# Second recurrence: one tanh for two gates, second expert layer three steps behind, and a plan for rare VectorE pieces

### What does this kernel compute?

```python
def _L2_cond_ref(x, Wk, Wr, c0, h0):
    x_proj = jnp.einsum('bli,ig->blg', x, Wk)
    def step(carry, xp_t):
        c, h = carry
        gates = xp_t + h @ Wr
        f, o, g = jnp.split(gates, 3, axis=-1)
        sf = jax.nn.sigmoid(f)
        c_new = c * sf + (1.0 - sf) * jnp.tanh(g)
        h_new = jax.nn.sigmoid(o) * jnp.tanh(c_new)
        return ((c_new, h_new), h_new)
...
def _L3_cond_ref(context_c, time_cond, ...):
...
    for e in range(E):
        h = jax.nn.gelu(context_c @ ew1[e] + eb1[e], approximate=True)
        y = h @ ew2[e] + eb2[e]
        out = out + w_be[:, e][:, None, None] * mask[e][None, :, None] * y
    shared = jax.nn.gelu(context_c @ sw1 + sb1, approximate=True) @ sw2 + sb2
    return out + shared
...
x = x + _L0_cond_ref(cond_1024, x, ...)
x = x + _L1_cond_ref(x, cond_1024, ...)
x = x + _L2_cond_ref(x, Wk, Wr, cond_1024, cond_1024)
x = x + _L3_cond_ref(x, cond_1024, ...)
```

### What does the change do?

- f and g of a step go through one tanh instruction with 64 output elements a partition (f's into slot 2 of `cell_mul` and an unused slot in front, g's into slot 1 of `cell_mul` and slot 3 of `cell_add`), written through a hand-made access pattern. The scan's constants change with it (`cell_mul` slots 0 and 3 are 0 and -1, `cell_add` slot 0 is 1), and `cell_add` slots 1 and 2 hold the cell with the factor -0.5.
- `down` of a step's blocks runs three steps later, not two; `Gh` and `Gl` have three buffers. At t = T two steps' blocks are done, and then it is two behind again.
- In the first step of a tile `down` is issued ahead of `up`. The four products that add x to the shared network's result are spread over its blocks f = 0, 2, 4, 6.
- `plan` gives each finished row and each half of a tile sum a step whose number modulo 8 is not 0, 1 or 6, one piece a step, where one is free within the limit.

```diff
--- before.py
+++ after.py
@@ -121,10 +121,10 @@
         late = early[:, :, :].rearrange("p i n -> p (i n)").bitcast(F32)
 
         G = late[:, 0:2 * MAX_BLOCKS * TC].rearrange("p (c j n) -> p c j n", c=2, n=TC)
-        Gh, Gl = (late[:, a * MAX_BLOCKS * TC:(a + 1) * MAX_BLOCKS * TC].bitcast(F16)
-                  .rearrange("p (c j n) -> p c j n", c=2, n=TC) for a in (2, 3))
-        x3_parts = late[:, 4 * MAX_BLOCKS * TC:4 * MAX_BLOCKS * TC + 2 * K * TC].bitcast(F16)\
+        Gh, Gl = (late[:, a * MAX_BLOCKS * TC // 2:(a + 3) * MAX_BLOCKS * TC // 2].bitcast(F16)
+                  .rearrange("p (c j n) -> p c j n", c=3, n=TC) for a in (4, 7))
+        x3_parts = late[:, 5 * MAX_BLOCKS * TC:5 * MAX_BLOCKS * TC + 2 * K * TC].bitcast(F16)\
             .rearrange("p (i h k n) -> p i h k n", i=2, h=2, k=K)
 
         Sh, Sl = sb("Sh", [P, SPLIT], F16), sb("Sl", [P, SPLIT], F16)
@@ -151,8 +151,14 @@
 
 
 
-        cell_mul, cell_add, cells = (stage[:, 0, n * 4 * K * B:(n + 1) * 4 * K * B].rearrange("p (j s) -> p j s", s=4)
-                                     for n in range(3))
+        CELL = 4 * K * B
+        cell_void, cell_mul, cell_add, cells = (stage[:, 0, n * CELL:(n + 1) * CELL].rearrange("p (j s) -> p j s", s=4)
+                                                for n in range(4))
+        cell_gates = bass.AP(cell_void.tensor, cell_void.offset,
+                             [cell_void.ap[0], [4, K * B], [CELL + 1, 2], [CELL + 2, 2]])
         fg_sum, o_sum = sb("fg_sum", [P, 2 * K, B]), sb("o_sum", [P, K, B])
         hs32, hs16 = temp(4 * K * B).rearrange("p (i j s) -> p i j s", i=2, s=2), sb("hs16", [P, K * B, 2], F16)
         h32 = stage[:, 1, 0:CH * K * B].rearrange("p (k n) -> p k n", k=K)
@@ -328,9 +334,36 @@
 
         ups = lambda t: max(0, min(t, LAST_UP) - FIRST_UP + 1)
 
+        def downs_at(t):
+            behind = [t - 3] if t < T else [T - 3, T - 2] if t == T else [t - 2]
+            return [s for s in behind if s >= FIRST_UP]
         def finished_at(t):
 
-            return [(q, m) for q, m, f in blocks_at(t - 3) if f == FC - 1]
+            return [(q, m) for s in downs_at(t - 1) for q, m, f in blocks_at(s) if f == FC - 1]
+        last_down = lambda t: ups(max(downs_at(t), default=0))
+        def plan():
+            free = {t for t in range(T) if t % CH not in (0, 1, 6)}
+            rows, sums = {}, {}
+            for n, (i, a, z) in enumerate(SUMS):
+                for k in range(K) if i < N_TILES - 1 else ():
+                    place = next(s for s in range((i + 1) * TS + 2, T) if s in free)
+                    free.discard(place)
+                    sums[place] = (n, k)
+            for t in range(FIRST_UP, LAST_UP + 4):
+                for q, m in finished_at(t):
+                    place = next((s for s in range(t, min(t + 3, T)) if s in free), t)
+                    free.discard(place)
+                    rows.setdefault(place, []).append((q, m, t))
+            return rows, sums
+        ROWS_AT, SUMS_AT = plan()
 
         def after(engine, signal, count):
 
@@ -485,14 +518,13 @@
 
                 acc = bank[5 + q % 2][:, 0:D]
                 for n, (part, w) in enumerate(((Gh, E2h), (Gh, E2l), (Gl, E2h))):
-                    last = nc.tensor.matmul(acc, part[:, t % 2, j, :], w[:, m, f * D:(f + 1) * D],
+                    last = nc.tensor.matmul(acc, part[:, t % 3, j, :], w[:, m, f * D:(f + 1) * D],
                                             start=f == 0 and n == 0, stop=False, skip_group_check=True)
-                if m == 0 and f == 0:
-                    for k in range(K):
-                        for h in range(2):
-                            last = nc.tensor.matmul(acc[:, k * P:(k + 1) * P], x[:, h, k, :], I64[:, :],
-                                                    start=False, stop=False, skip_group_check=True)
+                if m == 0 and f % 2 == 0:
+                    k, h = divmod(f // 2, 2)
+                    last = nc.tensor.matmul(acc[:, k * P:(k + 1) * P], x[:, h, k, :], I64[:, :],
+                                            start=False, stop=False, skip_group_check=True)
                 return last
 
             def step3_up(t):
@@ -508,12 +540,12 @@
 
             def step3_down(t):
 
-                if t > FIRST_UP + 1:
-                    pe.wait_ge(gl_ready, ups(t - 2))
-                    for j, (q, m, f) in enumerate(blocks_at(t - 2)):
+                for s in downs_at(t):
+                    pe.wait_ge(gl_ready, ups(s))
+                    for j, (q, m, f) in enumerate(blocks_at(s)):
                         if f == 0:
                             after(pe, y_ready, q - 1)
-                        last = down(t - 2, j, q, m, f, x3_of(t - 2))
+                        last = down(s, j, q, m, f, x3_of(s))
                     last.then_inc(down_done, 1)
 
             def time_products():
@@ -543,8 +575,12 @@
                 if t == TS:
                     time_products()
                 if t >= FIRST_UP:
+                    first = (t - FIRST_UP) % TS == 0
+                    if first:
+                        step3_down(t)
                     step3_up(t)
-                    step3_down(t)
+                    if not first:
+                        step3_down(t)
             for t in range(T, LAST_UP + 3):
                 if t == T + ROUTED:
                     token_weights()
@@ -655,15 +691,15 @@
             def step2(t):
                 c, u = chunk_at(t)
                 act.wait_ge(fg_ready, t + 1)
-                gates = fg_sum[:, :, :].rearrange("p (g m) b -> p g (m b)", g=2)
-                nc.scalar.activation(cell_add[:, :, 0::3], gates[:, 1, :, None].broadcast_to([P, K * B, 2]), ACT.Tanh,
-                                     scale=UNSCALE / 4)
-                nc.scalar.activation(cell_mul[:, :, 2], gates[:, 0], ACT.Tanh, scale=UNSCALE / 4).then_inc(fg_tanh, 1)
+                gates = fg_sum[:, :, :].rearrange("p (g m) b -> p (m b) g", g=2)
+                nc.scalar.activation(cell_gates, gates[:, :, :, None].broadcast_to([P, K * B, 2, 2]), ACT.Tanh,
+                                     scale=UNSCALE / 4).then_inc(fg_tanh, 1)
                 act.wait_ge(o_ready, t + 1)
                 nc.scalar.activation(gz[:, :], flat(o_sum[:, :, :]), ACT.Tanh, scale=UNSCALE / 4).then_inc(o_tanh, 1)
                 act.wait_ge(c_ready, t + 1)
                 nc.scalar.activation(tcell[:, :], cells[:, :, 3], ACT.Tanh, scale=0.5).then_inc(c_tanh, 1)
-                nc.scalar.activation(cell_add[:, :, 1:3], cells[:, :, 3:4].broadcast_to([P, K * B, 2]), ACT.Identity)
+                nc.scalar.activation(cell_add[:, :, 1:3], cells[:, :, 3:4].broadcast_to([P, K * B, 2]), ACT.Identity,
+                                     scale=-0.5)
                 if u == 0 and t >= CH:
                     act.wait_ge(x3_added, t)
                     x3_high(t - CH)
@@ -696,8 +732,8 @@
             def hidden_high(t):
                 n = len(blocks_at(t))
                 act.wait_ge(gelu_ready, ups(t))
-                act.wait_ge(down_done, ups(t) - 2)
-                nc.scalar.activation(Gh[:, t % 2, 0:n, :], G[:, t % 2, 0:n, :], ACT.Identity).then_inc(gh_ready, 1)
+                act.wait_ge(down_done, ups(t) - 3)
+                nc.scalar.activation(Gh[:, t % 3, 0:n, :], G[:, t % 2, 0:n, :], ACT.Identity).then_inc(gh_ready, 1)
 
             act.wait_ge(x3_added, T)
             x3_high(T - CH)
@@ -978,10 +1014,10 @@
                 nc.vector.scalar_tensor_tensor(lo, x, 2.0, hi, ALU.mult, ALU.subtract).then_inc(x2_parts, CH)
                 if a == 0:
 
-                    for slot, factor in ((0, 0.0), (1, -2.0), (3, 0.5)):
-                        nc.vector.memset(cell_mul[:, :, slot], factor)
+                    for cell, slot, value in ((cell_mul, 0, 0.0), (cell_mul, 3, -1.0), (cell_add, 0, 1.0)):
+                        nc.vector.memset(cell[:, :, slot], value)
                     for slot in (1, 2):
-                        nc.vector.tensor_scalar(cell_add[:, :, slot], flat(cond[:, :, :]), 2.0, None, ALU.mult)
+                        nc.vector.tensor_scalar(cell_add[:, :, slot], flat(cond[:, :, :]), -1.0, None, ALU.mult)
                     nc.vector.tensor_scalar(halves(hh_), cond[:, :, :], 2.0, None, ALU.mult).then_inc(s_hi_ready, 1)
                     dve.wait_ge(s_hi_ready, 1)
                     nc.vector.scalar_tensor_tensor(halves(hl_), cond[:, :, :], 2.0, halves(hh_),
@@ -1044,21 +1080,21 @@
 
                 n = len(blocks_at(t))
                 dve.wait_ge(gelu_ready, ups(t))
-                after(dve, down_done, ups(t) - 2)
-                nc.vector.tensor_copy(Gh[:, t % 2, 0:n, :], G[:, t % 2, 0:n, :]).then_inc(gh_ready, 1)
+                after(dve, down_done, ups(t) - 3)
+                nc.vector.tensor_copy(Gh[:, t % 3, 0:n, :], G[:, t % 2, 0:n, :]).then_inc(gh_ready, 1)
 
             def hidden_low(t):
 
                 n = len(blocks_at(t))
```

(26 more changed lines are left out.)

### Where does the old version spend its time?

The page is one execution under the profiler, slowest core; times in us unless marked ns, Lnnn a source line. Parts: engine busy times, 40 slices in busy tenths (PEclk is TensorE's granted clock), DMA queues, the critical chain, the costliest instruction groups (busy, mean ns, idle before and its releaser), DMA issues.

```text
span 1217.7 us, 57652 instructions
## 1 busy us (share of the span) xinstructions
PE 1101.9 (90%) x24190; PEld 995.9 (82%) x24190; DVE 968.5 (80%) x5033; ACT 621.2 (51%) x3092; POOL 0.2 (0%) x4
## 2 busy tenths in 40 slices
PE   6888888898889888987479999999999999999997
PEld 6777777787778777876368899899889899999986
DVE  6688888888888888888878887877878777777778
ACT  3444444444444444444246666666666666666674
POOL 0000000000000000000000000000000000000000
PEclk9999999999999999999999999999999999999998
DMA  6010011001101110100000000000000000000002
GB/s 205 16 29 25 20 29 29 19 27 29 29 16 29 29 29 16 29 24 24 2 2 4 3 3 3 3 3 3 3 3 3 3 3 3 3 3 3 3 3 70
DMA packets 10452, 23.90 MB, mean 20 GB/s; under 512 B 1992, under 2 KB 4688, under 8 KB 10192
## 3 DMA queue, kind: packets, MB, share of 16 engines
q1 hardware_dynamic: 9760, 20.14, 5.7%
q10 hardware_dynamic: 432, 0.08, 0.0%
HBM read 18.12 MB, written 2.10 MB: 17 GB/s over the span
## 4 chain that ended last, share of the span: by engine, by line
PE 79%; DVE 12%; ACT 5%; issue 3%; DMA 0%; ACTq 0%; DVEq 0%
PE bank L316 27%; PE bank L479 15%; PE bank L488 14%; PE bank L294 9%; PE bank L449 6%; PE bank L443 6%; DVE hs L775 4%; ACT pre L621 4%; ACT gr L610 1%; DVE rh_hi L892 1%; DVE X L1197 1%; DVE X L967 1%; PE bank L361 1%; DVE fg_sum L1017 0%; DVE early L1054 0%
## 5 line engine op out<-in xcount | busy, mean ns | idle before, releaser
L479 PE MATMUL bank<-early,Sh 128*128 128x128 f16 x2272 | 233.8, 220 | 4.6 <-DVE early L997 4.6
L488 PE MATMUL bank<-Sh,early 128*128 128x256 f16 x1136 | 231.3, 273 | 5.0 <-DVE early L1054 4.9
L316 PE MATMUL bank<-hs,early 128*128 128x8 f16 x4080 | 186.5, 169 | 53.9 <-DVE hs L775 51.2
L316 PEld LDWEIGHTS bank<-hs,early 128*128 128x128 f16 x4080 | 148.7, 105 | 94.3 <-DVE hs L775 89.3
L479 PE MATMUL bank<-early,Sl 128*128 128x128 f16 x1136 | 204.7, 220 | 0.0
L479 PEld LDWEIGHTS bank<-early,Sh 128*128 128x128 f16 x2272 | 182.7, 98 | 6.7 <-DVE early L997 6.4
L687 ACT ACTIVATE early<-bank,eb1s 128x128 f32<-128x128 f32 x568 | 170.6, 356 | 10.3 <-PE bank L479 5.4
L443 PE MATMUL bank<-h_parts,Sl 128*128 128x8 f16 x3072 | 152.0, 167 | 19.8 <-DVE h_parts L1033 19.4
L443 PEld LDWEIGHTS bank<-h_parts,Sl 128*128 128x128 f16 x3072 | 119.0, 97 | 50.9 <-DVE h_parts L1033 38.0
L488 PE MATMUL bank<-Sl,early 128*128 128x256 f16 x568 | 155.3, 273 | 0.0
L659 ACT ACTIVATE stage<-fg_sum 128x32 f32<-128x32 f32 x256 | 59.3, 231 | 164.8 <-DVE fg_sum L1017 164.7
(11 more groups left out here) (148 smaller groups left out, 2317.6 us busy)
## 6 DMA issues: line engine op xcount, KB each, us to landing
stage<-in_split SPq DMA_DIRECT2D x32, 384.0 KB, 3.2
out<-rows_last SPq DMA_DIRECT2D x16, 128.0 KB, 2.4
X<-in_xT SPq DMA_DIRECT2D x3, 512.0 KB, 11.7
pre<-in_c SPq DMA_DIRECT2D x1, 768.0 KB, 4.5
pre<-in_w SPq DMA_DIRECT2D x1, 768.0 KB, 6.6
pre<-in_u SPq DMA_DIRECT2D x1, 768.0 KB, 7.9
early<-in_eb SPq DMA_DIRECT2D x1, 640.0 KB, 3.9
X<-in_xT SPq DMA_DIRECT2D x1, 384.0 KB, 9.4
```

Source lines behind the costliest of these rows:

```text
L316: last = nc.tensor.matmul(psum[:, m, :], w[:, gate, k, m * P:(m + 1) * P], a[:, k * B:(k + 1) * B], start=False, stop=False, skip_group_ch ...
L479: last = nc.tensor.matmul(out_, w[:, m, cols], x[:, h, k, :], start=k == 0 and n == 0, stop=k == K - 1 and n == 2)
L488: last = nc.tensor.matmul(acc, part[:, t % 2, j, :], w[:, m, f * D:(f + 1) * D], start=f == 0 and n == 0, stop=False, skip_group_check=True)
```

### How fast was the old version?

| | |
|---|---|
| median of 3 runs | 1219.52 us (1218.51 to 1219.69) |
| the profiled execution | 1219.43 us, span 1217.7 us |
| PE busy | 1101.9 us (90%) |
| DVE busy | 968.5 us (80%) |
| ACT busy | 621.2 us (51%) |
| chain that ended last | PE 79%, DVE 12%, ACT 5%, issue 3% |
| granted TensorE clock, mean | 0.997 |

### What was predicted before the run?

Plain steps of the second recurrence were taken as bound by the serial chain, with TensorE's floor close. Terms of 9, 8, 5 and 3 us sum to 25, less 2 for overlap: 1196.5 us, between 1188 and 1208.

### Did it help?

Change in run time: -1.4%.

The changed kernel takes 1202.63 us (median of 4 runs, 1200.94 to 1203.38) against 1219.61 us for the kernel before in the same comparison: a ratio of 0.986, 95% interval 0.9848 to 0.9873, or 17.0 us less (1.4%). The forecast was 1196.5 us in a range of 1188 to 1208; the time lies in the range, and a quarter of the forecast saving of 23 us did not come.

What follows compares the result with a forecast made beforehand.

Steps and rivals of the forecast that it cites:

- plain steps are bound by the chain: Second recurrence: a plain step of 2.15 us is bound by its serial chain, not by TensorE.
- The merged tanh: f and g in one tanh of about 0.27 us, scan 0.07 us earlier: 0.06 us over some 160 steps, 9 us.
- a finished row of 0.41 us: On VectorE in the second recurrence, it holds the scan back in one step of four once the tanh is merged.
- Three steps behind: Three-block steps meet two-block second-layer work: TensorE about 2.35 us a step, not 2.45; 0.09 us over 96 steps, 8 us.
- a slack of 0.1 us: TensorE's idle time in a step with a projection of x, putting its own work at about 2.05 us.
- The order of the first step: Second-layer products go ahead of TensorE's 0.41 us wait for the split of x, at 14 tile starts: 5 us.
- Spreading the products of x and halving the sums: Four products of x spread over four steps, and tile sums halved: 3 us together.
- The slower case: Strided 64-element tanh about 0.4 us, later gelu inputs at tile starts delay the chain: 0.06 us a step, 1228 us; slower 0.03.

### Why was the prediction right in direction and range, and too large?

The main cause of the 17 us is the shorter serial chain of the second recurrence together with the reordering at the first step of each tile. With only the merged tanh on the kernel before, the recurrence took 577.8 us instead of 586.4 (8.6 less, 1209.9 us in all); with only the order of the first step undone in the changed kernel, it took 575.1 instead of 568.3 (6.8 more, 1208.8 us). The two make 15.4 of the 18.1 us that the recurrence lost, though one is measured by adding it and the other by taking it out. Taken out of the changed kernel one at a time, the tanh, the order and three behind are worth 6.8, 6.8 and 1.6 us, 15.2 together; the 2.9 left belong to the parts without a run of their own and to what the parts share.

**That plain steps are bound by the chain: right.** A plain two-block step went from 2.15 to 2.10 us with one tanh and back to 2.15 with two, while steps of tiles with all experts did not move with two (38.43 us a tile against 38.44).

**The merged tanh, forecast at 0.06 us a step over 160 steps, 9 us: right in sum, by two misses that cancel.** It saved 0.05 us a step: one instruction of 0.29 us instead of 0.27 as forecast. Alone it reached more steps than 160, since the two-block steps of full tiles were chain-bound too, and gave 8.6 us. Beside the other parts it gave 6.8. The forecast also counted on a finished row of 0.41 us holding the scan back in one step of four. That did not happen: with a row the scan starts 0.59 us after the reduction, without one 0.58, and both steps are 2.10 us.

**Three steps behind, forecast at 0.09 us over 96 steps, 8 us: this is the main step that failed.** With the second layer put back to two steps behind the changed kernel took 1202.6 us, no more than with three. The forecast took TensorE's own work in a two-block step as 2.05 us, so that the steps between the three-block ones held 0.10 us of idle TensorE. It is 2.10: with the cell's tanh left out of the hidden state the chain was 0.17 us shorter (steps without expert blocks fell from 2.125 to 1.96), VectorE waited 0.29 us for TensorE in plain steps, and they stayed at 2.10. So the two-block step of 2.15 held only 0.05 us of idle TensorE, and the tanh takes that by itself. Three behind saves 0.33 us a full tile, in the steps where no x is projected, and in the recurrence 1.6 us in all; 0.8 us at the end goes the other way. The 0.15 us a masked tile that it also costs come from where the plan puts a finished row: with the tile sums one step later a masked tile is 33.73 us, against 33.79 with two behind. Two behind together with the later sums was not run.

The term was too large by its own figures too. Evening 2.76 and 2.05 gives 2.405 us a step, not 2.35, against 2.455 before: 0.05 us a step where x is projected, not 0.09 or 0.10. With the 2.10 that was measured it is 2.43, which is the step of the changed kernel.

The misreading can be seen in the rows of the kernel before, TensorE's weight loads (PEld) and matmuls (PE) at the turn of a step:

```profile
901.56 0.10 PEld L488 LDWEIGHTS bank<-Sh,early 128*128 128x128 f16 x1
...
901.67 0.27 PE L488 MATMUL bank<-Sh,early 128*128 128x256 f16 x1
901.77 0.32 PEld L443 LDWEIGHTS bank<-h_parts,Sl 128*128 128x128 f16 x10
901.78 0.40 PE L443 MATMUL bank<-h_parts,Sl 128*128 128x8 f16 x10
...
902.07 0.36 PE L449 MATMUL bank<-h_parts,Sh 128*128 128x16 f16 x8
```

of the changed one:

```profile
891.21 0.10 PEld L521 LDWEIGHTS bank<-Sh,early 128*128 128x128 f16 x1
...
891.32 0.27 PE L521 MATMUL bank<-Sh,early 128*128 128x256 f16 x1
891.37 0.37 PEld L476 LDWEIGHTS bank<-h_parts,Sl 128*128 128x128 f16 x10
891.43 0.39 PE L476 MATMUL bank<-h_parts,Sl 128*128 128x8 f16 x10
...
891.68 0.34 PE L482 MATMUL bank<-h_parts,Sh 128*128 128x16 f16 x8
```

and of the changed one with the cell's tanh left out, where VectorE waits for TensorE:

```profile
883.72 0.10 PEld L521 LDWEIGHTS bank<-Sh,early 128*128 128x128 f16 x1
...
883.83 0.27 PE L521 MATMUL bank<-Sh,early 128*128 128x256 f16 x1
883.83 0.41 PEld L476 LDWEIGHTS bank<-h_parts,Sl 128*128 128x128 f16 x10
...
883.94 0.40 PE L476 MATMUL bank<-h_parts,Sl 128*128 128x8 f16 x10
...
884.19 0.34 PE L482 MATMUL bank<-h_parts,Sh 128*128 128x16 f16 x8
```

The prediction read a slack of 0.1 us where a weight load started 0.1 us after the one before it had ended (901.66 to 901.77). But the matmuls stand back to back in all three kernels: 0.11 us from the 256-column one to the next, which is its own length in the stream. The true slack is one line on, from the first small product to the next group: 0.29 us before, 0.25 after, 0.04 us, and with the cell's tanh left out it is 0.25 again. The gap between the loads went from 0.11 to 0.06 to 0.01 us, while the step went from 2.15 to 2.10 and stayed there. The Trainium skill, TensorE: Matmul & The Clock Gate, section "Step-by-step: what each phase is for", says that weight loads are pulled ahead of matmuls in flight while matmuls keep their order, and that a stream of matmuls costs about its columns; 256 columns at 2.4 GHz are 107 ns as an estimate from it, and the 0.11 us here agree (the granted clock of these stretches is 1.00, the 2.4 GHz level). A gap between loads beside a long matmul is thus no gap in TensorE's work.

**The order of the first step, forecast at 5 us: right in kind, and too small.** The second layer's products ahead of the first layer's hide TensorE's 0.41 us wait for the split of x, 14 times, whole. Undone, it cost 0.46 to 0.47 us in 13 tiles and 0.60 in one, 6.8 us in the recurrence and 6.1 in the medians. (The forecast's 0.41 times 14 is 5.7, and was rounded down, as were the two terms above, whose products are 9.6 and 8.6.)

**Spreading the products of x and halving the sums, forecast at 3 us: wrong.** Neither was undone in a run of its own; their worth is read from steps of different kernels. Spreading took 0.22 us out of one step of a masked tile (2.32 to 2.10), and put about 0.055 us into each of three others (2.15 or 2.16 where a plain step is 2.10): TensorE has no idle time there. With the merged tanh alone these four steps took 2.32 and three times 2.10, 8.62 us, and now 8.57, so that spreading is worth 0.05 us a tile. The halved sums gave at most 0.18 us a masked tile (2.28 us with the tanh alone, now 2.10), and a finished row that the plan put beside the adding of states took 0.19 us a masked tile back, so that spreading and halving together brought next to nothing in the masked tiles. Giving that row a free step by starting the sums one step later took another 2.0 us out of the recurrence, and the kernel then took 1199.5 us. The forecast did not lay the planned pieces out step by step, which the code allows.

The scan started 0.79 us after the reduction behind both pieces, and 0.58 behind one of them. That VectorE takes its pieces in the order of the program is in the Trainium skill, TensorE: Matmul & The Clock Gate, section "Architectural detail: the array is 16× 32×32, not 1× 128×128" (VectorE's and ScalarE's queues are strictly first in, first out); the trace agrees.

**The slower case did not come.** It rested on a tanh of 0.4 us and on late gelu inputs. The tanh took 0.29 us. The gelu inputs did come later: from 587 to 1180 us ScalarE waited 10.9 us for them in all, and 3.3 in the kernel before. But the second and third steps of a masked tile are 2.10 us, so this lengthened nothing there.

### What carries over to other kernels?

When a chain is nearly as long as an engine's own work, measure that work before moving load about: shorten the chain by leaving something out, and see at what length the step stops (here 2.10 us, with the forecast resting on 2.05). TensorE's slack is read from the starts of its matmuls, not from gaps between weight loads. A plan that places rare pieces needs its fallbacks printed: one piece a tile that found no free step cost 2 us in the recurrence, where the whole change gained 18.

### What did the runs show of the hardware?

A tanh over 64 elements a partition took more than the growth from 16 to 32 promised. Means of ScalarE's groups by form from 640 to 1150 us, three of the kernel before, then one of the changed one:

```profile
L659 ACT ACTIVATE stage<-fg_sum 128x32 f32<-128x32 f32 x222 | 51.4, 231 | 129.7 <-DVE fg_sum L1017 129.7
L665 ACT ACTIVATE tcell<-stage 128x16 f32<-128x16 f32 x222 | 51.0, 230 | 61.8 <-DVE stage L1027 61.8
...
L661 ACT ACTIVATE stage<-fg_sum 128x16 f32<-128x16 f32 x222 | 47.6, 214 | 0.0
```

```profile
L695 ACT ACTIVATE stage<-fg_sum 128x64 f32<-128x64 f32 x229 | 66.5, 291 | 123.4 <-DVE fg_sum L1053 122.6
```

From 16 to 32 elements it is 17 ns more, and from 32 to 64 it is 60 ns more. The cell's tanh (L665) has only 16 elements and takes 230 ns, as long as the 32-element one, so that these times do not go by the number of elements alone, and the 17 ns that the forecast went by were a weak guide. The Trainium skill, ScalarE: Activation LUTs, section "Step-by-step: what each stage is for", has 0.833 ns an element once the pipe is full; the first growth is near that (1.1), the second is more than twice it (1.9). Its section "What ACT_TABLE_LOAD costs" gives 186 ns + 0.833 ns an element for an instruction with immediate scale and bias, which would be 239 ns for 64 as an estimate from it; the trace has 291, and that decides. When the f and g parts went apart again, the 32-element one with its outputs in two far places took 0.26 us against 0.23 before, so the scattered output pattern is a likely reason; it was not tried with another pattern of 64.

In the profiled run of the changed kernel the granted clock reads 0.50 from about 18 us to about 628 us, in the kernel before 1.00. Windows of the changed kernel (busy us of each engine, then granted clock):

```profile
300.00:500.00 200.00, 177.97 (x4193) 157.49 (x4190) 163.13 (x952) 84.39 (x412) 0.00 (x0) 0.50 0.09 25
600.00:622.00 22.00, 10.57 (x280) 9.23 (x280) 17.89 (x83) 7.23 (x41) 0.00 (x0) 0.50 0.01 1
```

This is 1.2 GHz by the record, 2.4 before, and still the mean matmul of the first recurrence's largest group is 169 ns in both, its weight load 105 ns in both, and the second recurrence starts at 586.5 against 587.2 us. Steps without expert blocks, most of which fall into this stretch, are 2.125 us in the changed kernel and the same with the merged tanh alone, where the record reads 1.00. Two of the four runs of the changed kernel have a mean of 0.74 (1200.9 and 1202.3 us), two 1.00 (1203.4 and 1203.0 us). The time didn't follow the record as a halved clock would, and none of the differences above rests on it. Why it differs stays open.
